# The first stage of a quantised FFN: rounding through int16, and maxima taken from the gelu itself

### What is the reference?

```python
def _quant_act_int8(x):
    amax = jnp.maximum(jnp.quantile(jnp.abs(x), 1.0 - 0.005), 1e-5)
    s = 127 / amax
    return jnp.clip(jnp.round(x * s), -128, 127) / s

x = x + gnn(layernorm(x), edge_index, W, b)
h = layernorm(layernorm(x)) * g + b                 # called h2 in the kernel
h = _quant_act_int8(h) @ ternary(w1).T              # 10000 x 64
h = gelu(h, exact)
x = x + _quant_act_int8(h) @ ternary(w2).T
```

### Which lines change?

The rounding writes int16 (bounded above by 127, saturated), and a second pass copies int16 to bf16. The gelu goes to a scratch tile with two buffers; the maxima are taken from it without an absolute value, and GpSimd copies it to `G`. The check of the second search, which sends the kernel to its full scan of `|G|`, now asks for a smallest sampled value of at least 0.18, above the size of gelu's negative values. The ring buffer of a load comes free after the first pass.

```diff
-            ga = sb(c, "h_abs", [P, 2, P])
+            ga = sb(c, "h_gelu", [P, 2, P])
+            qi = sb(c, "h_rounded", [P, 2, D], I16)
@@ SyncE, load(t)
-                        sp.wait_ge(s_q, t.t - 7)
+                        sp.wait_ge(s_r, t.t - 7)
@@ GpSimd, keep(t)
                         nc.gpsimd.tensor_copy(by_order[0:rows, bass.ds(t.half * 2, n), :],
-                                              top16[0:rows, t.po, 0:8 * n].rearrange("p (a k) -> p a k", k=8)).then_inc(s_c, 1)
+                                              top16[0:rows, t.po, 0:8 * n].rearrange("p (a k) -> p a k", k=8))
+                        wide = TAIL if t.last else P
+                        nc.gpsimd.tensor_copy(G[0:rows, bass.ds(t.half * P, wide)], ga[0:rows, t.po, 0:wide]).then_inc(s_c, 1)
@@ ScalarE, gelu(t)
-                        g = G[0:rows, bass.ds(t.half * P, n)]
-                        nc.scalar.activation(g, pu[t.po][0:rows, 0:n], ACT.Gelu, scale=kap[0:rows, 1:2]).then_inc(s_G, 1)
-                        after(act, s_top, t.half - 1)
-                        wait_alone(act, s_G, t.half + 1)
-                        nc.scalar.activation(ga[0:rows, t.po, 0:n], g, ACT.Abs).then_inc(s_A, 1)
+                        after(act, s_c, t.half - 1)
+                        nc.scalar.activation(ga[0:rows, t.po, 0:n], pu[t.po][0:rows, 0:n], ACT.Gelu, scale=kap[0:rows, 1:2])\
+                            .then_inc(s_G, 1)
@@ VectorE
-                        v.tensor_scalar(h2_buf[:, s, :], h2_buf[:, s, :], kap[:, 0:1], MAGIC, ALU.mult, ALU.add)\
-                            .then_inc(s_r, 1)
+                        after(dve, s_q, t.t - 1)
+                        v.tensor_scalar(qi[:, t.odd, :], h2_buf[:, s, :], kap[:, 0:1], QMAX, ALU.mult, ALU.min,
+                                        saturate=True).then_inc(s_r, 1)
@@ bounded(t)
-                        v.tensor_scalar(qs[:, t.slot, :], h2_buf[:, place(t)[0], :], -MAGIC, QMAX, ALU.add, ALU.min).then_inc(s_q, 1)
+                        v.tensor_copy(qs[:, t.slot, :], qi[:, t.odd, :]).then_inc(s_q, 1)
@@ largest(t)
-                        wait_alone(dve, s_A, t.half + 1)
+                        wait_alone(dve, s_G, t.half + 1)
@@ second search
-                        2: lambda: st.link(v.tensor_scalar(chk[:, 0:1], low[:, 0:1], 2.0 ** -60, None, ALU.is_lt)),
+                        2: lambda: st.link(v.tensor_scalar(chk[:, 0:1], low[:, 0:1], GELU_DIP, None, ALU.is_lt)),
```

More of the change, by code:

```diff
@@ L22 @@
 from concourse.alu_op_type import AluOpType as ALU
-F32, F16, BF16, I32 = mybir.dt.float32, mybir.dt.float16, mybir.dt.bfloat16, mybir.dt.int32
+F32, F16, BF16, I32, I16 = mybir.dt.float32, mybir.dt.float16, mybir.dt.bfloat16, mybir.dt.int32, mybir.dt.int16
 ACT = mybir.ActivationFunctionType
@@ L53 @@
 TG = 2 * PAIRS
+GELU_DIP = 0.18
 class Tile:
@@ L1542, in build @@
             pu = [ps(c, f"h_pu{i}", [P, 512]) for i in range(2)]
-            s_id, s_kap, s_r, s_q, s_T, s_qt, s_u, s_G, s_A, s_top, s_c, s_dve = (sem(c, "h_" + n) for n in (
+            s_id, s_kap, s_r, s_q, s_T, s_qt, s_u, s_G, s_top, s_c, s_dve = (sem(c, "h_" + n) for n in (
                 "constants_ready", "scales_ready", "rounded", "q_ready", "turned", "qT_ready", "multiplied",
-                "gelu_ready", "abs_ready", "largest_ready", "kept", "dve_steps"))
+                "gelu_ready", "largest_ready", "kept", "dve_steps"))
             with nc.Block() as block:
```

### What did one profiled run look like?

The page is one execution under the profiler, slowest core; times in us unless marked ns, Lnnn a source line. Parts: engine busy times, 40 slices in busy tenths (PEclk is TensorE's granted clock), DMA queues, the critical chain, the costliest instruction groups (busy, mean ns, idle before and its releaser), DMA issues. The chain is left out here.

```text
span 1361.2 us, 24078 instructions
## 1 busy us (share of the span) xinstructions
PE 1116.3 (82%) x6912; PEld 601.3 (44%) x6912; DVE 1162.9 (85%) x2517; ACT 743.3 (55%) x977; POOL 630.9 (46%) x402
## 2 busy tenths in 40 slices
PE   3599999999999999999999999999951588723332
PEld 3545554444555555555555455555521466510000
DVE  8777799999999999998988888898757699888887
ACT  7554566656666666666666666666531599700000
POOL 1235555664666666666656565665444233200000
PEclk8799999999999999999999999999985799855555
DMA  4335555455555555555555555555318999669999
GB/s 158 125 110 178 162 186 161 160 172 184 186 177 183 183 182 174 193 163 181 175 177 185 185 185 177 182 173 182 120 51 333 408 388 367 230 265 404 417 419 400
DMA packets 90375, 294.10 MB, mean 216 GB/s; under 512 B 13628, under 2 KB 13636, under 8 KB 90340
## 3 DMA queue, kind: packets, MB, share of 16 engines
q1 hardware_dynamic: 72036, 231.72, 49.6%
q10 hardware_dynamic: 11264, 40.97, 7.4%
q0 software_dynamic: 7040, 21.00, 5.1%
HBM read 149.74 MB, written 122.92 MB: 200 GB/s over the span
## 5 line engine op out<-in xcount | busy, mean ns | idle before, releaser
L953 PE MATMUL prod<-Whi,yhi 128*128 128x512 f16 x1264 | 376.7, 380 | 8.7 <-issue 6.0
L953 PE MATMUL prod<-Whi,ylo 128*128 128x512 f16 x1264 | 376.4, 379 | 0.0
L953 PE MATMUL prod<-Wlo,yhi 128*128 128x512 f16 x1264 | 376.4, 379 | 0.0
L873 POOL TENSOR_TENSOR rows_b<-rows_b,lng 128x1024 f32<-128x1024 f32 x79 | 186.3, 2358 | 179.6 <-ACT rows_b L919 179.6
L875 POOL TENSOR_TENSOR rows_b<-rows_b,lnb 128x1024 f32<-128x1024 f32 x79 | 188.2, 2383 | 6.2
L953 PEld LDWEIGHTS prod<-Wlo,yhi 128*128 128x128 f16 x1264 | 123.8, 98 | 149.7 <-issue 1.0
L953 PEld LDWEIGHTS prod<-Whi,ylo 128*128 128x128 f16 x1264 | 123.8, 98 | 149.4 <-issue 0.6
L953 PEld LDWEIGHTS prod<-Whi,yhi 128*128 128x128 f16 x1264 | 120.3, 98 | 141.7 <-issue 10.8
L303 POOL TENSOR_TENSOR rows_b<-rows_a,rows_b 128x1024 f16<-128x1024 f32 x40 | 85.4, 2134 | 164.0 <-ACT rows_b L291 157.1
L919 ACT ACTIVATE rows_b<-x,cf_e 128x1024 f32<-128x1024 f32 x79 | 98.0, 1241 | 89.3 <-DVE cf_e L1035 89.3
L1012 DVE SCALAR_TENSOR_TENSOR x<-prod,dout,rows_a 128x1024 f32<-128x1024 f32 x79 | 101.0, 1279 | 47.0 <-PE prod L953 44.7
(11 more groups left out here) (340 smaller groups left out, 1738.1 us busy)
## 6 DMA issues: line engine op xcount, KB each, us to landing
rows_a<-in_x SPq DMA_DIRECT2D x78, 512.0 KB, 4.5
x_rows<-x SPq DMA_DIRECT2D x78, 512.0 KB, 2.9
h_rows<-rows_b SPq DMA_DIRECT2D x78, 512.0 KB, 5.3
x_resident<-h_rows SPq DMA_DIRECT2D x78, 512.0 KB, 5.3
rows_a<-rows_b SPq DMA_DIRECT2D x160, 128.0 KB, 2.4
x_resident<-x_rows SPq DMA_DIRECT2D x40, 512.0 KB, 15.0
out_rows<-x_resident ACTq DMA_DIRECT2D x40, 512.0 KB, 5.7
o_x<-x_rows SPq DMA_DIRECT2D x38, 512.0 KB, 6.5
```

The costliest lines, as they stand in the source:

```text
L873: nc.gpsimd.tensor_tensor(hs[:, b.slot, :], hs[:, b.slot, :], lng[:, :], ALU.mult).then_inc(S["h1_ready"], 1)
L953: last = nc.tensor.matmul(prod[t.odd][:, hh], y[:, t.odd, dd], W[:, d, hh], start=(d == 0 and y is yhi and W is Whi), stop=(d == DC - 1 an ...
```

### What were the times without the change?

| what | before |
|---|---|
| median of 3 runs | 1364.79 us |
| the profiled execution: time / span | 1363.71 / 1361.2 us |
| TensorE busy over the span | 1116.3 us (82%) |
| VectorE busy | 1162.9 us (85%) |
| ScalarE busy | 743.3 us (55%) |
| GpSimd busy | 630.9 us (46%) |
| first rounding / last maximum of the stage | about 1067 / 1183 us |

### What did the forecast say?

Transfers, ScalarE and TensorE were to bound the h2 stage at a coupled 1.30 us a tile; 0.10 us less for each of 79 tiles, 8 us, plus part of about 0.5 us in the tail, gave 1356.5 us, range 1352.5 to 1362.5.

### Did it help?

New time over old: 0.9931, so faster.

The changed kernel takes 1356.31 us (median of 4 runs, 1355.42 to 1357.65) against 1365.03 us (4 runs, 1364.01 to 1365.53) for the kernel before: ratio 0.9931, 95% interval 0.9915 to 0.9946, so 8.7 us or 0.7% faster.

The account below looks back on a forecast made before the run.

Parts of the forecast that it names:

- The rounding keeps its speed, the copy gets faster: VectorE's two passes in the h2 stage: first at most its 739 ns, second half of 683 ns, about 0.35 us.
- the feared 1.15 us: VectorE's saturating int16 conversion loses the fast mode, 739 ns becoming about 1.15 us; time near 1376 us; chance of slower 0.07.
- VectorE falls to about 1.1 us a tile and no longer limits: h2 stage: with the cheaper second pass, VectorE needs about 1.1 us a tile and stops limiting.
- the sum: VectorE's estimate of about 1.1 us a tile, with first pass at most 739 ns and second about 0.35 us.
- Transfers, ScalarE and TensorE meet at 1.24 to 1.29 us a tile; coupled, 1.30: New pace of the 79-tile h2 stage: these three limit together at 1.30 us a tile, 0.10 us less each.
- ScalarE's 1.28: ScalarE in the h2 stage without absolute values: 100.8 us for 79 tiles, 1.28 us a tile.
- TensorE's 1.24: TensorE in the middle of the h2 stage: busy 8.85 of 10 us, about 1.24 us a tile.
- the row at 407 GB/s: Profile rate of full loads in the h2 stage; a 524 KB tile at that rate takes 1.29 us.
- GpSimd's copy is hidden: h2 stage: GpSimd's 128x128 copy each pair should hide in idle time; two gelu scratch buffers spare ScalarE a wait.
- The tail: End of the h2 stage: the absolute value leaves it, about 0.5 us, where the copy comes back in part.

### Why was the prediction right, and which steps of it were not?

**The main cause of the gain.** Most of the stage is a loop that handles 8 tiles in each of its 8 turns, and its pace was held by two engines at once. Before the change VectorE needed 1.41 us a tile and ScalarE 1.37 (what each held the loop at when the other had been relieved), and the change took work from both. A turn of the loop fell from 11.30 to 10.01 us. With VectorE's part alone (int16 rounding and 16-bit copy, the absolute value kept) it took 10.97 us and the kernel 1364.31 us; with the absolute value taken out alone it took 11.28 us and the kernel 1363.59 us, both against 1365.94. Only both together gave 1356.31 against 1365.03. The forecast had these engines (and TensorE) close together, relieved both, and sized the gain at 8 us; 8.7 were measured.

**The rounding keeps its speed, the copy gets faster: right, one term undersized.** The rounding to int16 with saturation was expected at no more than the 739 ns of the float pass and took 748, so the feared 1.15 us did not come. The copy of int16 to bf16 was put at about 350 ns and took 423.

**"VectorE falls to about 1.1 us a tile and no longer limits": wrong.** It takes 1.22 us a tile inside a turn of the loop, as much as ScalarE. Timeline rows of VectorE in the changed kernel:

```profile
1109.32 0.75 DVE L1680 TENSOR_SCALAR h_rounded<-x_resident,kap 128x1024 int16<-128x1024 f32 x1
1109.98 0.42 DVE L1687 CAST x_resident<-h_rounded 128x1024 bf16<-128x1024 int16 x1
1110.32 0.22 DVE L1696 MAX8 h_top<-h_gelu 128x8 f32<-128x64 f32 x1
1110.46 0.21 DVE L1697 MAX8 h_top<-h_gelu 128x8 f32<-128x64 f32 x1
1110.58 0.73 DVE L1680 TENSOR_SCALAR h_rounded<-x_resident,kap 128x1024 int16<-128x1024 f32 x1
1111.23 0.42 DVE L1687 CAST x_resident<-h_rounded 128x1024 bf16<-128x1024 int16 x1
1111.76 0.75 DVE L1680 TENSOR_SCALAR h_rounded<-x_resident,kap 128x1024 int16<-128x1024 f32 x1
```

A pair takes 1109.32 to 1111.76, 2.44 us. Besides the 423 ns of the copy there is an item that the sum did not have: the int16 tile has two buffers, so a rounding waits for the cast right ahead of it. It begins 0.53 us after that cast's start (1111.23 to 1111.76), where a maximum that need not wait begins 0.34 us after one (1109.98 to 1110.32). With four buffers in place of two a rounding, too, began 0.35 us after the cast. ScalarE in the same stretch:

```profile
1107.59 2.21 ACT L1654 ACTIVATE x_resident<-h_pT,h_pos 128x1024 bf16<-128x1024 bf16 x2
1109.69 0.36 ACT L1647 ACTIVATE h_gelu<-h_pu,kap 128x128 f32<-128x128 f32 x1
1109.94 2.29 ACT L1654 ACTIVATE x_resident<-h_pT,h_pos 128x1024 bf16<-128x1024 bf16 x2
1112.13 0.36 ACT L1647 ACTIVATE h_gelu<-h_pu,kap 128x128 f32<-128x128 f32 x1
1112.38 2.30 ACT L1654 ACTIVATE x_resident<-h_pT,h_pos 128x1024 bf16<-128x1024 bf16 x2
1114.58 0.36 ACT L1647 ACTIVATE h_gelu<-h_pu,kap 128x128 f32<-128x128 f32 x1
1115.09 1.11 ACT L1654 ACTIVATE x_resident<-h_pT,h_pos 128x1024 bf16<-128x1024 bf16 x1 [0.16 <-PE h_pT L1614]
```

Its pair takes 2.44 us too (1109.69 to 1112.13), with no gap in most of them; a wait of 0.16 us for TensorE comes once in a turn of the loop. It comes from VectorE, one of whose eight roundings in a turn starts 1.44 us after the one before (1111.76 to 1113.20) in place of 1.18 to 1.28; TensorE then waits for that tile, and ScalarE for TensorE:

```profile
1113.20 0.75 DVE L1680 TENSOR_SCALAR h_rounded<-x_resident,kap 128x1024 int16<-128x1024 f32 x1
...
1114.36 0.62 PE L1614 MATMUL h_pT<-h_ident,x_resident 128*128 128x128 bf16 x8 [0.21 <-DVE x_resident L1687]
```

Giving the int16 tile four buffers moved the loop by 0.07 us only, cutting an eighth of ScalarE's copy by 0.14, both by 0.27 (all measured with half of each load left out, which by itself leaves the loop at 10.01 us), and taking 0.3 us in 10 from TensorE by 0. VectorE and ScalarE are again nearly tied, TensorE is next at 1.18 us a tile (0.55 + 0.08 + 0.55 us from start to start of its three groups). What holds the last tenths of the loop was not separated further.

**"Transfers, ScalarE and TensorE meet at 1.24 to 1.29 us a tile; coupled, 1.30": wrong in its mechanism, near in its sum.** The pace is 1.25, not 1.30, and not the transfers': with half of each load left out the loop stayed at 10.01 us. The terms for the two engines were too high as well. ScalarE's 1.28 was its busy time by tile, and records overlap (the same sum gave it 1.43 before the change, where the loop ran at 1.41); its pair of 2.44 us makes it 1.22. TensorE's 1.24 was its busy share at the old pace, and it needs 1.18. At 409 GB/s eight tiles need 10.25 us and the loop took 10.01, which it can do while the ring of eight buffers holds a lead. Queue and issues of 1066 to 1166 us:

```profile
q1 hardware_dynamic: 11174, 40.64, 102.0%
...
x_resident<-h_rows SPq DMA_DIRECT2D x70, 512.0 KB, 8.0
```

The queue never rests (the measure can come out slightly above 100%) and a load lands 8.0 us after its issue, where it took 5.3 before. The last one lands at about 1166.8 us (issued at 1158.9, 7.9 us to landing), some 2.4 us ahead of the last rounding at 1169.16. So the row at 407 GB/s bounds the average of the whole stage, from not far off, and not the pace of the loop.

The loss came near the start, and the forecast had no term for it. Eight tiles lie ready when the stage begins, and the ninth comes through the queue behind x1 rows. VectorE was ready for it 11.1 us after the first rounding (1066.18 to 1077.32), where the kernel before began it after 12.5 (1065.34 to 1077.83); it waited 2.15 us, TensorE idled with it and fell to 1.2 GHz until about 1086 us. How long the wait is also varies with chance: the x1 loads, which the change doesn't touch, began 33.5 to 35.1 us ahead of the first rounding in the ten traces, and in the six with half of each load left out the wait was between 0.66 and 2.66 us. Over the eight turns the pace alone is worth 8 x 1.29 = 10.3 us and the stage got 9.1 shorter; with half the loads, a wait of 0.66 us and the clock at full it got 12.3 shorter (118.4 to 106.1 us). So the wait and the slow clock gave back about 3 us; that halving the loads removed them is not shown, since with half the loads and ScalarE's shorter copy they were there again (2.13 us, mean clock 0.66 from 1076 to 1086 us). A pace forecast 0.05 too slow and an unforeseen loss at the start cancelled; that 1356.5 us came so close to 1356.31 is partly luck.

**GpSimd's copy is hidden: nothing in the trace speaks against it.** It takes 393 ns, GpSimd waits 68 us of the stage for maxima, and ScalarE shows no wait for GpSimd in the stage. It was not taken out by itself; with the copy in and the two float passes put back the loop took 11.28 us against 11.30, so it cost nothing at that pace.

**The tail.** From the end of the last 16-bit pass to the next stage it took 4.9 us before and 4.6 now: 0.3 us, in place of the about 0.5 less a part that was forecast.

### What carries over to other kernels?

When two engines are both nearly full, relieve both or neither: here each half alone gave 0.1%, hardly clear of noise, and the pair 0.7%. Before pricing the next limit, add up each remaining engine back to back, waits for its own last instruction included, and look at the start of the stage apart from its middle, since a faster consumer meets there a queue that was filled for something else. An average transfer rate just below demand need not set the pace of a stage with a ring of buffers: here the engines ran at 1.25 us a tile and the transfers needed 1.28, but the loads had run on at 407 GB/s through the stretch near the start in which the engines stood or ran slowly. A busy time divided by the number of tiles is an upper estimate of what an engine needs, since records overlap.

### What did the runs show that I had not expected?

- VectorE's pass of 1,024 float32 to int16 with saturation costs 748 ns, of int16 to bf16 423 ns, of float32 to bf16 683 ns.
- A rounding that waits for the cast just before it on the same engine starts 0.53 us after the cast's start; a maximum, or with four buffers a rounding, with no such wait starts 0.34 to 0.35 us after it.
- Relieving the waits of VectorE made its own roundings less even (0.98 to 1.77 us from one start to the next in place of 1.17 to 1.45) and gave 0.07 us in a loop of 10.
- An idle time of 2.00 us of TensorE, behind one late load, came with a fall to 1.2 GHz until about 1086 us. Its length alone doesn't decide it. In the trace with half of each load left out and four int16 buffers TensorE idled 1.19 us and the turning behind it took 1.03 us; in the one with half of each load left out and nothing else changed it idled 1.58 us, the turning took 0.62 and the clock stayed full. In each of these traces it had idled 1.31 us once before, with 2.4 to 3.2 us between the starts behind the two. What tells them apart is not shown.
- What lies behind the stage took between 176.0 and 179.4 us in the traces, a spread of more than a third of the change's gain.
